# Strassen's block products for x times L and x times L squared in groups 1 to 3 of an adjacency network

## The edit

Only groups 1 to 3 change, in stage Y. X (nodes by batch pairs) and the matrix are each cut in 2x2 blocks, and the four output blocks are made from seven block products by Strassen's scheme in Winograd's form, once for L ("a") and once for L^2 ("b"): 14 products, each one PSUM bank, each of 12 matmuls with 256 moving columns. Three of the seven use sums of blocks of X and of the matrix, one only a sum of X, one only a sum of the matrix, two use neither. The sums over the matrices are made in group 0 by POOL (`m_sum`), split by ACT and POOL (`m_win`). The sums of x are made in place by POOL at the end of the group before (`x_sums`), split by ACT and DVE (`x_win`). DVE adds the products up in fp32 in `s01` and `s2`, ACT makes the high halves and POOL the low halves of the result. Views of the setup move within `z_all` to make room.

```diff
+    Y_PLAN = [("p1a", 0), ("p4a", 1), ("p1b", 2), ("p4b", 3), ("p2a", 4), ("p2b", 5), ("p6a", 6), ("p7a", 7),
+              ("p5a", 0), ("p6b", 2), ("p7b", 4), ("p3a", 5), ("p5b", 6), ("p3b", 7)]
+    Y_SPLIT = ["c11a", "c11b", "c21a", "c22a", "c21b", "c12a", "c22b", "c12b"]
+    Y_FREED = {0: "c22a", 1: "c21a", 2: "u2b", 3: "c21b", 4: "u3b", 5: "c12a", 6: "c22b", 7: "c12b"}
...
+            pool.wait_ge(bank_read, U["bias_3"] + 1)
+            for p in range(2):
+                for t in range(T):
+                    pool.tensor_tensor(m_sum[p][:, t], m_pow[:, p, 0, t, :], m_pow[:, p, 1, t, :],
+                                       ALU.add).then_inc(m_whole, 1)
...
+                pool.tensor_tensor(b11, b12, b11, ALU.subtract).then_inc(m_summed, 1)
...
+            for p in range(2):
+                for i in range(1, 5):
+                    pool.wait_ge(m_win_hi, p * 4 + i)
+                    pool.tensor_tensor(m_win[p][:, i - 1, 1], m_block(p, i), m_win[p][:, i - 1, 0],
+                                       ALU.subtract).then_inc(m_win_lo, 1)
+            def x_sums(g):
+                a11, a12, a21, a22 = (X_PLACE[i] for i in (2, 4, 3, 1))
+                pool.wait_ge(x_lo, g + 1)
+                pool.tensor_tensor(a22, a21, a22, ALU.add).then_inc(x_summed, 1)
...
+            def y_low(name, g):
+                pool.wait_ge(act_read, g * ACT_PER + (ACT_SETUP + act_nth_v[name]))
+                pool.tensor_tensor(y_block(name, 1), halves(y_sum[name]), y_block(name, 0),
+                                   ALU.subtract).then_inc(y_lo, 1)
...
                 if not first:
-                    for b in range(GB):
-                        hi_of(V_Y1 + b, feats[:, 1, b, 0, :], 1.0 / L_SCALE)
-                    for b in range(GB):
-                        hi_of(V_Y2 + b, feats[:, 2, b, 0, :], 1.0 / L_SCALE)
+                    x_win_high(0)
+                    x_win_high(1)
+                    p1_out("a")
+                    x_win_high(2)
+                    x_win_high(3)
+                    p1_out("b")
+                    for name in Y_SPLIT:
+                        y_high(name)
...
+                    if first and t >= 2:
+                        p = t - 2
+                        act.wait_ge(m_summed, p * 4 + 4)
+                        for i in range(1, 5):
+                            act.activation(m_win[p][:, i - 1, 0], m_block(p, i), ACT.Copy).then_inc(m_win_hi, 1)
...
+                def add_product(dst, product, term):
+                    dve.wait_ge(matmuls_done, u0 + Y_NTH[product])
+                    return dve.scalar_tensor_tensor(dst, banks[:, Y_BANK[product], :], 1.0 / L_SCALE, term, ALU.mult,
+                                                    ALU.add)
...
                 if not first:
-                    for b in range(GB):
-                        low(V_Y1 + b, feats[:, 1, b, 0, :], feats[:, 1, b, 1, :], 1.0 / L_SCALE)
-                    for b in range(GB):
-                        low(V_Y2 + b, feats[:, 2, b, 0, :], feats[:, 2, b, 1, :], 1.0 / L_SCALE)
+                    for n in range(4):
+                        x_win_low(n)
+                    c11("a")
+                    c11("b")
+                    u2("a")
+                    u3("a")
+                    c21("a")
+                    u4_c22(0, "a")
+                    u2("b")
+                    u3("b")
+                    c21("b")
+                    c12(0, "a")
+                    u4_c22(1, "b")
+                    c12(1, "b")
...
+                def block_product(name, sta, mov):
+
+                    dst = banks[:, Y_BANK[name], :]
+                    for b in range(2):
+                        for k in range(2):
+                            mm = product(dst[:, b * (N // 2):(b + 1) * (N // 2)], parts(lambda h: sta(h, k, b)),
+                                         parts(lambda h: mov(h, k)), b == 0 and k == 0, b == 1 and k == 1)
+                    mm.then_inc(matmuls_done, 1)
...
-                for p, v0 in () if first else ((0, V_Y1), (1, V_Y2)):
-                    for b in range(GB):
-                        free_v(v0 + b)
-                        for t in range(T):
-                            mm = product(bank(v0 + b), parts(lambda h: x_nodes[:, h, t, b, :]),
-                                         parts(lambda h: m_pow[:, p, h, t, :]), t == 0, t == T - 1)
-                        mm.then_inc(matmuls_done, 1)
+                if not first:
...
+                    for p, y in enumerate("ab"):
+                        former(Y_BANK["p1" + y])
+                        block_product("p1" + y, x_of(0, 0), m_of(p, 0, 0))
+                        former(Y_BANK["p4" + y])
+                        block_product("p4" + y, x_of(1, 1), m_sum_of(p, 4))
+                    for p, y in enumerate("ab"):
+                        former(Y_BANK["p2" + y])
+                        block_product("p2" + y, x_of(0, 1), m_of(p, 1, 0))
+                    former(Y_BANK["p6a"])
+                    pe.wait_ge(x_win_lo, g * 4 - 3)
+                    block_product("p6a", x_sum(2), m_sum_of(0, 2))
...
+                    after("u3a")
+                    block_product("p3b", x_sum(4), m_of(1, 1, 1))
...
-                            pe.wait_ge(bank_read, u0 + max(v - NB + 1, V_Y2 + b + 1))
+                            if v - V_S < NB:
+                                after(Y_FREED[(HALF + v - V_S) % NB])
+                            else:
+                                free_v(v)
+                            pe.wait_ge(y_lo, g * len(Y_SPLIT) + Y_LOW[f"c{1 + b // 2}{1 + t // 2}b"])
```

More of the change, by code:

```diff
@@ L74, in resnorm_kernel @@
     FORMER = {name: max([m for m in range(n) if PLAN[m][1] == b], default=None) for n, (name, b) in enumerate(PLAN)}
-    V_Y1 = 0
-    V_Y2 = V_Y1 + GB
-    V_S = V_Y2 + GB
+    Y_PLAN = [("p1a", 0), ("p4a", 1), ("p1b", 2), ("p4b", 3), ("p2a", 4), ("p2b", 5), ("p6a", 6), ("p7a", 7),
+              ("p5a", 0), ("p6b", 2), ("p7b", 4), ("p3a", 5), ("p5b", 6), ("p3b", 7)]
+    Y_READS = [("c11a", 2), ("c11b", 2), ("u2a", 1), ("u3a", 1), ("c21a", 1), ("c22a", 1), ("u2b", 1), ("u3b", 1),
+               ("c21b", 1), ("c12a", 1), ("c22b", 1), ("c12b", 1)]
+    Y_SPLIT = ["c11a", "c11b", "c21a", "c22a", "c21b", "c12a", "c22b", "c12b"]
+    Y_BANK = dict(Y_PLAN)
+    Y_NTH = {name: n + 1 for n, (name, _) in enumerate(Y_PLAN)}
+    Y_READ = {name: sum(k for _, k in Y_READS[:n + 1]) for n, (name, _) in enumerate(Y_READS)}
+    Y_LOW = {name: n + 1 - len(Y_SPLIT) for n, name in enumerate(Y_SPLIT)}
+    Y_FREED = {0: "c22a", 1: "c21a", 2: "u2b", 3: "c21b", 4: "u3b", 5: "c12a", 6: "c22b", 7: "c12b"}
+    V_S = len(Y_PLAN)
+    assert sum(k for _, k in Y_READS) == V_S
     V_T1 = V_S + T * GB
@@ L86, in resnorm_kernel @@
     SETUP = len(PLAN) - V_S
-    assert PER % NB == HALF
-    assert all(BANK[PLAN[SETUP + v - NB][0]] == (HALF + v) % NB for v in range(V_S, V_S + NB))
+    assert (PER - V_S) % NB == HALF
+    assert all(BANK[PLAN[SETUP + v - NB][0]] == (HALF + v - V_S) % NB for v in range(V_S, V_S + NB))
     CONSTS = 6
@@ L95, in resnorm_kernel @@
     PLACES = NB // 2
-    assert (HALF + PER) % NB == 0
     assert PAIRS == 2 * PLACES
@@ L111, in bank @@
         def bank(v, cols=512):
-            return banks[:, (HALF + v) % NB, 0:cols]
+            return banks[:, (HALF + v - V_S) % NB, 0:cols]
         def room(name, cols=512):
@@ L168, in resnorm_kernel, with quarter, early_view @@
         zf = z_all[:, :, :].rearrange("p h n -> p (h n)")
-        cursor = [0]
+        QUARTER = GB * N
+        def quarter(h, q):
+            return z_all[:, h, q * QUARTER:(q + 1) * QUARTER]
+        room_left = [(0, 0, 0), (1, 0, 0), (1, 2, 0), (1, 1, 0)]
         def setup_view(cols):
[L172 to L181, removed]
+            for n, (h, q, used) in enumerate(room_left[:3]):
+                if used + cols <= QUARTER:
+                    room_left[n] = (h, q, used + cols)
+                    return quarter(h, q)[:, used:used + cols]
+            assert False
+        def early_view(cols):
+            h, q, used = room_left[3]
+            assert used + cols <= QUARTER
+            room_left[3] = (h, q, used + cols)
+            return quarter(h, q)[:, used:used + cols]
+        adj_sb = quarter(0, 1).rearrange("p (t m) -> p t m", t=T)
+        l_sb = quarter(1, 3).rearrange("p (t m) -> p t m", t=T)
+        at_sb = quarter(0, 2).rearrange("p (t m) -> p t m", t=T)
+        l_split = quarter(0, 3).bitcast(F16).rearrange("p (h t m) -> p h t m", h=2, t=T)
+        m_sum = [quarter(h, 1).rearrange("p (t m) -> p t m", t=T) for h in range(2)]
+        m_win = [quarter(h, 3).bitcast(F16).rearrange("p (i h t m) -> p i h t m", i=4, h=2, t=2) for h in range(2)]
+        coef_t = early_view(COEFS * CW).rearrange("p (j c) -> p j c", j=COEFS)
         forced = setup_view(EULER_STEPS * CW).rearrange("p (j c) -> p j c", j=EULER_STEPS)
@@ L188, in resnorm_kernel @@
         wd_t = setup_view(D)
```

(179 more changed lines are left out.)

## What the kernel has to compute

```
x: (16, 512, 128); adj: (512, 512)                 # batch, node, feature
h = x @ fc_in_w.T + fc_in_b
8 times: h = h + 1/8 * (sigmoid(alpha)*0.5*(adj @ h - h) + h @ w_eff - h + x)
x1 = layernorm(x + h)                              # first layer
agg = A_hat @ x1                                   # A_hat: adj + I, scaled by degrees
out = batchnorm(relu(batchnorm(agg @ W1.T + b1)) @ W2.T + b2)
return layernorm(x1 + out)
```

## The kernel as it stood

| | before |
|---|---|
| time, median of 3 | 441.92 us |
| the profiled execution's own time | 441.06 us |
| its span in the trace | 439.0 us |
| PE busy | 424.4 us, 97% of the span, 2108 matmuls |
| DVE busy | 254.1 us, 58% |
| ACT busy | 181.0 us, 41% |
| POOL busy | 56.9 us, 13% |
| chain that ended last | PE 76%, issue 9%, DVE 9%, ACT 3%, POOL 1% |

### Its profile

The page is one execution under the profiler, slowest core; times in us unless marked ns, Lnnn a source line. Parts: engine busy times, 40 slices in busy tenths (PEclk is TensorE's granted clock), DMA queues, the critical chain, the costliest instruction groups (busy, mean ns, idle before and its releaser), DMA issues.

```text
span 439.0 us, 6135 instructions
## 1 busy us (share of the span) xinstructions
PE 424.4 (97%) x2108; PEld 217.1 (49%) x2108; DVE 254.1 (58%) x810; ACT 181.0 (41%) x341; POOL 56.9 (13%) x82
## 2 busy tenths in 40 slices
PE   6999999999999999999999999999999999999992
PEld 4555556544444555444446544444564443334771
DVE  5886646668562355659234558652455737334975
ACT  5433321223852101187221125832112376995494
POOL 1000000003500000070000005200000260000453
PEclk9999999999999999999999999999999999999997
DMA  8220000003080000206100003260000011000166
GB/s 228 47 51 1 1 1 0 2 0 96 1 191 1 0 1 1 77 20 161 32 0 0 0 0 96 90 101 0 0 0 0 0 46 50 0 0 1 28 174 183
DMA packets 35313, 18.47 MB, mean 42 GB/s; under 512 B 17231, under 2 KB 34270, under 8 KB 34782
## 3 DMA queue, kind: packets, MB, share of 16 engines
q1 hardware_dynamic: 34228, 17.70, 15.7%
q10 hardware_dynamic: 1066, 0.53, 0.4%
HBM read 5.64 MB, written 4.19 MB: 22 GB/s over the span
## 4 chain that ended last, share of the span: by engine, by line
PE 76%; issue 9%; DVE 9%; ACT 3%; POOL 1%; DVEq 0%; ACTq 0%; POOLq 0%
PE banks L937 21%; PE banks L939 21%; PE banks L938 21%; PE banks L1212 4%; PE banks L988 1%; DVE stats L821 1%; PE banks L1143 1%; PE banks L1216 1%; ACT s L482 1%; PE banks L1169 1%; DVE stats L844 1%; DVE feats L765 1%; DVE s L817 1%; DVE x_nodes L662 1%; POOL rstd L351 1%
## 5 line engine op out<-in xcount | busy, mean ns | idle before, releaser
L351 POOL TENSOR_TENSOR rstd<-var,half 128x4 f32<-128x4 f32 (+1 forms) x26 | 30.0, 1153 | 281.6 <-DVE var L831 268.3
L937 PE MATMUL banks<-coef,feats 128*128 128x384 f16 x192 | 62.7, 326 | 0.0
L939 PE MATMUL banks<-coef,feats 128*128 128x384 f16 x192 | 62.6, 326 | 0.0
L938 PE MATMUL banks<-coef,feats 128*128 128x384 f16 x192 | 62.6, 326 | 0.0
L765 DVE SCALAR_TENSOR_TENSOR feats<-banks,feats 128x512 f16<-128x512 f32 x40 | 26.6, 686 | 51.1 <-ACT feats L458 51.1
L789 DVE SCALAR_TENSOR_TENSOR s<-banks,bias 128x256 f32<-128x256 f32 x64 | 27.1, 424 | 40.5 <-PE banks L939 40.1
L937 PE MATMUL banks<-m_pow,x_nodes 128*128 128x512 f16 x128 | 48.6, 379 | 0.0
L938 PE MATMUL banks<-m_pow,x_nodes 128*128 128x512 f16 x128 | 48.6, 379 | 0.0
L939 PE MATMUL banks<-m_pow,x_nodes 128*128 128x512 f16 x128 | 48.6, 379 | 0.0
L468 ACT ACTIVATE s_x<-s 128x512 f16<-128x512 f32 x16 | 10.1, 630 | 85.9 <-DVE s L793 85.9
L458 ACT ACTIVATE feats<-banks 128x512 f16<-128x512 f32 x40 | 23.9, 597 | 50.9 <-PE banks L939 50.3
(11 more groups left out here) (193 smaller groups left out, 718.8 us busy)
## 6 DMA issues: line engine op xcount, KB each, us to landing
s<-in_x SPq DMA_DIRECT2D x16, 256.0 KB, 3.7
x_all<-s_x SPq DMA_DIRECT2D x4, 1024.0 KB, 5.4
out<-feats SPq DMA_DIRECT2D x14, 256.0 KB, 2.8
z_all<-in_adj SPq DMA_DIRECT2D x4, 256.0 KB, 3.7
out<-feats ACTq DMA_DIRECT2D x2, 256.0 KB, 3.1
z_all<-in_L_gnn_W SPq DMA_DIRECT2D x2, 128.0 KB, 4.0
z_all<-in_L_gnn_w SPq DMA_DIRECT2D x1, 64.0 KB, 2.0
z_all<-in_L_gnn_fc_in_w SPq DMA_DIRECT2D x1, 64.0 KB, 5.4
```

Source lines behind the costliest of these rows:

```text
L351: pool.tensor_tensor(rstd[:, q, a:e], var[:, q, a:e], half[:, a:e], ALU.pow).then_inc(rstd_ready, 1)
L937: pe.matmul(dst, sta[0], mov[0], start=first, stop=False)
L938: pe.matmul(dst, sta[0], mov[1], start=False, stop=False)
L939: return pe.matmul(dst, sta[1], mov[0], start=False, stop=last)
```

## Measured

The edit saved 0.86% of the run time.

The changed kernel takes 437.83 us (median of 4, 437.56 to 438.93) against 441.84 us for the kernel before (median of 4, 441.68 to 441.98): a ratio of 0.9914, 95% interval 0.9897 to 0.9932. It is 4.0 us faster.

What follows compares the result with a forecast made beforehand. PE was taken to bound stage Y: 2.3 us saved a group, 6.9 us for three, other engines' work hidden, 0.3 us left for small waits. From 441.84 us this gave 435.3 us, range 433.8 to 439.5 us.

Steps and rivals of the forecast that it cites:

- The price of narrow matmuls: Stage Y on PE: about 0.41 ns per column and 3 to 4 ns beside it, so 0.110 us per 256-column matmul.
- The forecast of 2.3 us saved a group: Stage Y on PE: 96 x 0.216 = 20.7 us a group becomes 168 x 0.110 = 18.4 us.
- The 0.3 us set aside for small waits: An allowance of 0.3 us for small waits, left beside the saving of 6.9 us for three groups.
- The feared limit by weight loads: Stage Y: 98 ns loads not quite hidden, pitch 0.13 us, 21.8 us a group, kernel about 445.3 us; slower by over 0.2%: 0.09.
- The additions and halves were hidden: Stage Y: DVE 12.4, ACT 8.8, POOL 9.3 us, all under PE's 18.4 us; last low half 3.5 us into stage S.
- The four sums of x: Sums on POOL, 4.6 us, claimed to fall under the z stage.
- The step that failed: Group 0: POOL's 24 operations, 28 us, end before its first normalisation; DVE and ACT have slack, even if DVE slows a little.

## Review

### Why the prediction was right in direction and 2.5 us too low

**What set the measured time.** The new scheme shortens each of groups 1 to 3 by 2.36 us, 7.1 us together, and GpSimd's work for it in group 0 gives 4.15 us of that back. With that work cut to 16 columns an operation, the kernel took 433.69 us against 441.43 us for the kernel before; whole, it takes 437.83 us against 441.84. The forecast was 435.3 us. The two amounts come from the traces and leave 3.0 us, the difference of the two profiled spans; the medians differ by 4.0 us, and the last 1 us is not explained. The measured time lies in the stated range of 433.8 to 439.5 us partly by luck: the only loss that was given a price was one in the weight loads, and it did not come.

**The price of narrow matmuls was right.** It was worked out from the distances between the starts of 512-column and 384-column matmuls (0.216 and 0.1625 us) that 256 columns cost 0.110 us. The trace shows 168 of them in 18.34 us, 0.109 us each. (The forecast split the distance into 0.41 ns a column and 3 to 4 ns beside it; the two distances themselves give 0.416 ns and 2.5 ns, and so 0.109 us.) The forecast of 2.3 us saved a group was measured as 2.36 us. The 0.3 us set aside for small waits were not needed there.

**The feared limit by weight loads did not come.** The strongest way to a slower kernel was that a load of 98 ns for every 256-column matmul is not hidden and the distance grows to 0.13 us. The loads still take 98 ns, and the distance is 0.109 us, no more than the columns alone were priced at: they are hidden.

**The additions and halves were hidden, as forecast.** VectorE's last additions in the changed kernel ended at 227.14 us, 0.9 us after the last product had given way to stage S; the forecast said about 1 us. GpSimd's last low half ended at 229.44 us, 3.2 us after stage S began (forecast 3.5), and no matmul from 130 to 250 us waited. The four sums of x took 5.3 us instead of 4.6, from 202.14 to 207.46 us, nearly all under the z stage (202.72 to 207.91 us).

**The step that failed** is the one on group 0: that GpSimd's 24 operations there (sixteen sums over blocks of the matrices and eight low halves, each an fp32 value less its f16 copy) cost nothing, since VectorE has slack "even if POOL slows DVE a little". Three things in it were wrong. The slowing is not small: an operation of VectorE with two inputs in SBUF went from 0.68 to as much as 1.64 us while GpSimd read SBUF. The two also slow each other: the shortest of GpSimd's operations took 1.15 or 1.27 us, by their kind, and the longest 1.6 to 1.7 us, so its work took 33.2 us instead of 28 and ran on to 100.49 us. And the slack is there in stage S (up to 0.84 us of idle time before a bank), but the low halves of the matrices ran under the end of S and under stage T1, the first product with L^3. There one round on VectorE, ScalarE and VectorE again takes 2.59 us, just what TensorE's 12 matmuls for it take, so nothing is to spare: the additions of two rounds came 4.37 and 4.24 us apart instead of 2.59, and T1 began 0.73 us late, together the 4.15 us. With only the eight low halves cut to 16 columns, group 0 was 4.0 us shorter in the trace and the kernel took 434.81 us, 3.0 us less than whole and 1.1 us more than with all 24 cut; that difference was not settled, so the sixteen sums cost between 0.15 and 1.1 us. With ScalarE's eight copies cut instead it stayed at 438.02 us. And with 24 additions on GpSimd put into the kernel before, and nothing else of the change, it went from 441.43 to 447.69 us, of which the trace shows 5.3 us in group 0.

**The mechanism.** Twenty fills on GpSimd, busy for 37 us in the same place but reading nothing, left the kernel before at 441.03 us against 441.32 and VectorE's two-input operations at 0.69 us; so it is GpSimd's reads that hold up VectorE's operations with two SBUF inputs. The Trainium skill, "SBUF — State Buffer", section "Who interferes with whom", states that an instruction of VectorE with two SBUF inputs contends with one of GpSimd that reads SBUF, not with one that only writes it. The same page of the Trainium skill, section "SBUF: two separate sides", adds that the engine that starts first keeps the shared ports for its whole instruction while the other is blocked. This case's traces agree with the first and, in size, with the second: a low half of 0.68 us took up to 1.64 us, its own time and most of one GpSimd operation of 1.15 us, and one with an operand in PSUM kept its 0.68 us.

### What to carry to other kernels

Before work is given to an idle GpSimd, list which VectorE operations in the stretch it will run in read two operands from SBUF, and charge each of them up to most of one GpSimd operation (here 0.7 to 1.1 us where both engines were busy without a pause). In this case operations with a PSUM operand went free beside GpSimd's reads; fills, which only write, left even those with two SBUF operands alone, but not some tiny ones with one (below). Slack is to be read at the place where the added work ends, not only where it begins: GpSimd's sixteen sums under stage S cost 0.15 us in the trace, its eight low halves, most of them under stage T1, 4.0. A change that is worth its price in each pass of a loop can lose half of it in the one pass that prepares it. The low halves were done at 100.49 us and are first used in group 1, whose stage Y starts at 129.45 us; whether they could run later at no cost was not tried.

### What the runs showed of the hardware that was not expected

- The contention goes both ways: GpSimd's eight low halves in group 0 took 11.21 us, from 1.15 to 1.61 us each, with a median of 1.60, while operations of the same shape took 1.16 us in the loops, where VectorE's additions beside them read a PSUM bank.
- Six tiny `TENSOR_SCALAR` operations of VectorE (one or two columns each), 0.47 us together, took 2.00 us beside GpSimd's fills and ended 0.04 us after the first of them, although operations with two SBUF inputs were not held by fills. The Trainium skill, "SBUF — State Buffer", section "Who interferes with whom", states that `tensor_scalar` can enter modes that use two ports, when its operands meet their conditions, and that VectorE contends with GpSimd in these modes. The row agrees in kind; which mode they ran in is not shown here.
- Matmuls of 256 columns, each with a weight load of its own, followed one another at 0.109 us for 18 us on end, with PEld busy for 16.5 of 18.4 us in that stage.
